# Queries, keys and values as three fp32r products each, with a new order of calls

**Profiler page.** The page is one execution under the profiler, slowest core; times in us unless marked ns, Lnnn a source line. Parts: engine busy times, 40 slices in busy tenths (PEclk is TensorE's granted clock), DMA queues, the critical chain, the costliest instruction groups (busy, mean ns, idle before and its releaser), DMA issues.

```text
span 259.1 us, 6502 instructions
## 1 busy us (share of the span) xinstructions
PE 248.4 (96%) x2192; PEld 230.7 (89%) x2192; DVE 147.7 (57%) x338; ACT 118.8 (46%) x250; POOL 89.6 (35%) x106
## 2 busy tenths in 40 slices
PE   8999998998989988999999999999999999999994
PEld 5777777787668886999999999999999999999993
DVE  0226998877535797556456456456456456455444
ACT  1033554758335823654454444444444445445430
POOL 1516442525001423652332332332332332332440
PEclk9999999999999999999999999999999999999999
DMA  7960002003300000596356456346336356352002
GB/s 234 370 249 25 22 25 62 9 0 69 105 3 0 3 1 10 192 321 184 111 140 180 110 138 182 110 140 177 113 131 185 114 136 165 129 139 62 1 0 94
DMA packets 13684, 28.75 MB, mean 111 GB/s; under 512 B 1445, under 2 KB 3909, under 8 KB 13669
## 3 DMA queue, kind: packets, MB, share of 16 engines
q1 hardware_dynamic: 12068, 26.39, 34.1%
q10 hardware_dynamic: 1601, 2.16, 2.5%
HBM read 27.26 MB, written 0.68 MB: 108 GB/s over the span
## 4 chain that ended last, share of the span: by engine, by line
PE 84%; DVE 9%; ACT 3%; issue 2%; POOL 1%; DVEq 0%; ACTq 0%
PE ps L502 39%; PE ps L518 20%; PE ps L379 5%; PE ps L365 3%; PE ps L403 3%; PE ps L449 2%; PE ps L374 2%; PE ps L481 2%; PE ps L330 2%; PE ps L352 1%; PE ps L468 1%; DVE ke L744 1%; ACT L1047 1%; PE ps L415 1%; DVE st_mx L781 1%
## 5 line engine op out<-in xcount | busy, mean ns | idle before, releaser
L1319 POOL TENSOR_TENSOR ac<-gu,cb 128x296 f32<-128x296 f32 x68 | 58.9, 868 | 107.0 <-DVE gu L840 101.3
L502 PE MATMUL ps<-xhi,whi 128*128 128x296 f32 x272 | 81.3, 299 | 1.3 <-DVE gu L840 1.3
L502 PE MATMUL ps<-xlo,whi 128*128 128x296 f32 x272 | 81.2, 298 | 0.0
L502 PE MATMUL ps<-xhi,wlo 128*128 128x296 f32 x272 | 81.0, 298 | 0.0
L840 DVE TENSOR_TENSOR gu<-sg,ps 128x296 f32<-128x296 f32 x68 | 31.2, 459 | 49.3 <-ACT sg L1119 48.2
L1119 ACT ACTIVATE sg<-ps 128x296 f32<-128x296 f32 x68 | 28.4, 417 | 56.2 <-PE ps L502 55.1
L502 PEld LDWEIGHTS ps<-xhi,whi 128*128 128x128 f32 x272 | 51.2, 188 | 2.3 <-issue 2.2
L502 PEld LDWEIGHTS ps<-xlo,whi 128*128 128x128 f32 x272 | 51.2, 188 | 0.0
L502 PEld LDWEIGHTS ps<-xhi,wlo 128*128 128x128 f32 x272 | 51.1, 188 | 0.0
L833 DVE TENSOR_TENSOR wlo<-wst,whi 128x768 fp32r<-128x768 f32 x30 | 29.3, 977 | 24.8 <-ACT whi L1114 24.8
L518 PE MATMUL ps<-ahi,whi 128*128 128x296 f32 x136 | 40.8, 300 | 0.0
(11 more groups left out here) (104 smaller groups left out, 263.9 us busy)
## 6 DMA issues: line engine op xcount, KB each, us to landing
wst<-wexp SPq DMA_DIRECT2D x34, 384.0 KB, 4.1
cb<-combine SPq DMA_DIRECT2D x31, 296.0 KB, 3.7
wat<-wattn SPq DMA_DIRECT2D x4, 256.0 KB, 8.1
em<-emb ACTq DMA_DIRECT2D x3, 272.0 KB, 4.7
em<-emb SPq DMA_DIRECT2D x3, 272.0 KB, 5.0
ve<-rel_v ACTq DMA_DIRECT2D x1, 592.0 KB
out<-oT SPq DMA_DIRECT2D x2, 296.0 KB, 2.4
ve<-vt SPq DMA_DIRECT2D x4, 128.0 KB
```

The costliest lines, as they stand in the source:

```text
L502: mm = nc.tensor.matmul(ps[:, 2 * pair + mat, 0:TH], w[:, slot, a:a + 128], x[:, m, half(t)], start=(k == 0), stop=(k == 3 * MC - 1))
L1319: nc.gpsimd.tensor_tensor(ac[:, r, :], gu[:, r if place is None else place, :], cb[:, slot, half(t)], ALU.mult).then_inc(act_ready, 1)
```

**Old kernel.**

| | us |
|---|---|
| median of 3 executions | 263.6 (262.85 to 264.1) |
| the profiled execution, its own time | 261.44 |
| its span in the trace | 259.1 |
| TensorE (PE) busy | 248.4 (96%) |
| VectorE (DVE) busy | 147.7 (57%) |
| ScalarE (ACT) busy | 118.8 (46%) |
| GpSimd (POOL) busy | 89.6 (35%) |

**Task.**

```python
h = tok(x)                                  # patches @ W.T + b, class token, positions
xc = layernorm(h)                           # (h - mean) / sqrt(var + eps)
q, k, v = xc @ w_q.T, xc @ w_k.T, xc @ w_v.T
q, k = rotary(q), rotary(k)                 # 16 heads of 16
s = (q / 4) @ k.T + rel_term(q)             # causal, softmax
h = h + (softmax(s) @ v + rel_term(attn)) @ w_o.T
h = h + moe(layernorm(h))                   # 32 experts, top 8 by groups, 2 shared experts
```

**Patch.** Two tiles, `wah` and `wal`, hold the high and low parts of the weights of queries, keys and values; `xhi` and `xlo` hold those of `dT`. ScalarE makes the high parts, GpSimd the low part of the weights, VectorE the low part of `dT`. Each product becomes three fp32r products. The calls of all four engines are put in another order.

```diff
+        wah = sb("wah", [128, 3, MC, D], F32R, attn)
+        wal = sb("wal", [128, 3, MC, D], F32R, attn)
             def query_key(t, mat, s):
-                pe.wait_ge(wat_in[mat], 16)
-                pe.wait_ge(d_ready, t + 1)
+                pe.wait_ge(wah_ready, mat + 1)
+                pe.wait_ge(wal_ready, mat + 1)
+                pe.wait_ge(dhi_ready, t + 1)
+                pe.wait_ge(dlo_ready, t + 1)
...
                 for m in range(MC):
-                    mm = nc.tensor.matmul(ps[:, bank + s, 0:TH],
-                                          wat[:, mat, m, s * 128:(s + 1) * 128], dT[:, m, half(t)],
-                                          start=(m == 0), stop=(m == MC - 1))
+                    for k, (w, x) in enumerate(((wah, xhi), (wah, xlo), (wal, xhi))):
+                        mm = nc.tensor.matmul(ps[:, bank + s, 0:TH],
+                                              w[:, mat, m, s * 128:(s + 1) * 128], x[:, m, half(t)],
+                                              start=(m == 0 and k == 0), stop=(m == MC - 1 and k == 2))
             def values(g, j):
...
                     for m in range(MC):
-                        mm = nc.tensor.matmul(
-                            ps[0:PAIR, VALUE_BANKS[g] + j, (i % 2) * D:(i % 2 + 1) * D],
-                            dT[:, m, a:a + PAIR], wat[:, 2, m, :], start=(m == 0), stop=(m == MC - 1))
+                        for k, (x, w) in enumerate(((xhi, wah), (xhi, wal), (xlo, wah))):
+                            mm = nc.tensor.matmul(
+                                ps[0:PAIR, VALUE_BANKS[g] + j, (i % 2) * D:(i % 2 + 1) * D],
+                                x[:, m, a:a + PAIR], w[:, 2, m, :],
+                                start=(m == 0 and k == 0), stop=(m == MC - 1 and k == 2))
# TensorE, order of the start
             embed(1, 0)
+            mean(0, 0)
             embed(1, 1)
-            mean(0, 0)
             embed(1, 2)
+            variance(0, 0)
             embed(1, 3)
-            variance(0, 0)
+            query_key(0, 0, 0)
+            query_key(0, 0, 1)
+            spread_rs(0, 0)
             embed(1, 4)
             embed(1, 5)
-            spread_rs(0, 0)
-            query_key(0, 0, 0)
-            query_key(0, 0, 1)
+            query_key(0, 1, 0)
             mean(0, 1)
-            query_key(0, 1, 0)
...
# VectorE
+            def centred_low(t):
+                dve.wait_ge(dhi_ready, t + 1)
+                nc.vector.tensor_tensor(xlo[:, :, half(t)], dT[:, :, half(t)],
+                                        xhi[:, :, half(t)].bitcast(F32), ALU.subtract).then_inc(dlo_ready, 1)
             centre(0, 0)
+            centred_low(0)
             deviation(0, 0)
...
# ScalarE
+            def centred_high(t):
+                act.wait_ge(d_ready, t + 1)
+                nc.scalar.copy(xhi[:, :, half(t)], dT[:, :, half(t)]).then_inc(dhi_ready, 1)
+            def matrix_high(mat):
+                act.wait_ge(wat_in[mat], 16)
+                nc.scalar.copy(wah[:, mat, :, :], wat[:, mat, :, :]).then_inc(wah_ready, 1)
             act.wait_ge(cst_in, 16)
-            load_table(0, ACT.Sqrt)
+            matrix_high(0)
+            split_high(0, 0)
+            matrix_high(1)
             squares(0, 0)
+            centred_high(0)
             root(0, 0)
-            split_high(0, 0)
+            copy_rst(0)
             split_high(1, 1)
...
             score_copy(0, 0, 0)
+            load_table(0, ACT.Sqrt)
+            load_table(1, ACT.Exp)
             score_copy(0, 0, 1)
...
# GpSimd
+            def matrix_low(mat):
+                pool.wait_ge(wah_ready, mat + 1)
+                nc.gpsimd.tensor_tensor(wal[:, mat, :, :], wat[:, mat, :, :], wah[:, mat, :, :].bitcast(F32),
+                                        ALU.subtract).then_inc(wal_ready, 1)
+            matrix_low(0)
+            matrix_low(1)
             split_low(0)
-            split_low(1)
             sine(0, 0)
             sine(0, 1)
+            matrix_low(2)
+            split_low(1)
             sine(1, 0)
             sine(1, 1)
-            split_low(2)
             probabilities(0, 0)
...
             probabilities(1, 3)
+            split_low(2)
+            split_low(3)
```

More of the change, by code:

```diff
@@ L181, in build @@
         rst_ready, xn_ready, table_ready = sem("rst_ready"), sem("xn_ready"), sem("table_ready")
+        wah_ready, wal_ready = sem("wah_ready"), sem("wal_ready")
+        dhi_ready, dlo_ready = sem("dhi_ready"), sem("dlo_ready")
         qk_done = sem("qk_done")
@@ L420, in values @@
             def values(g, j):
-                pe.wait_ge(wat_in[2], 16)
-                pe.wait_ge(d_ready, g + 1)
+                pe.wait_ge(wah_ready, 3)
+                pe.wait_ge(wal_ready, 3)
+                pe.wait_ge(dhi_ready, g + 1)
+                pe.wait_ge(dlo_ready, g + 1)
                 if g == 0:
@@ L580, in _ @@
             scores(0, 1, 0)
+            query_key(1, 1, 1)
             scores(0, 1, 1)
-            query_key(1, 1, 1)
+            values(0, 0)
             scores(0, 2, 0)
             scores(0, 2, 1)
-            values(0, 0)
+            values(0, 1)
             turn(0, 0)
-            values(0, 1)
             turn(0, 1)
@@ L592, in _ @@
             scores(1, 0, 1)
+            scores(1, 1, 0)
             flip(0, 0)
             flip(0, 1)
-            scores(1, 1, 0)
             flip(0, 2)
+            scores(1, 1, 1)
+            scores(1, 2, 0)
             flip(0, 3)
+            scores(1, 2, 1)
             values(1, 0)
-            scores(1, 1, 1)
             flip(0, 4)
+            turn(1, 0)
             flip(0, 5)
-            scores(1, 2, 0)
-            scores(1, 2, 1)
+            turn(1, 1)
             flip(0, 6)
+            turn(1, 2)
             flip(0, 7)
-            turn(1, 0)
+            values(1, 1)
             flip(0, 8)
-            turn(1, 1)
-            turn(1, 2)
-            values(1, 1)
             turn(1, 3)
@@ L615, in _ @@
             context(0, 0)
+            context(0, 1)
             flip(1, 2)
             flip(1, 3)
-            context(0, 1)
+            project(0)
             flip(1, 4)
             flip(1, 5)
+            mean(1, 0)
             flip(1, 6)
             flip(1, 7)
-            project(0)
             flip(1, 8)
             flip(1, 9)
-            mean(1, 0)
+            variance(1, 0)
             context(1, 0)
             context(1, 1)
-            variance(1, 0)
+            spread_rs(1, 0)
             project(1)
-            spread_rs(1, 0)
             mean(1, 1)
+            gate_up(0, 0, 0, 0, None)
+            variance(1, 1)
+            gate_up(1, 1, 0, 1, None)
+            spread_rs(1, 1)
             logits(0)
[L634 to L638, removed]
             logits(1)
@@ L641, in _ @@
             gate_up(3, 3, 0, 1, 2)
+            keep_clock(TAIL_FILL // 2, 7)
+            down(0, 0, 0, 0, start=True)
             gate_up(0, 0, 1, 0, 3)
@@ L644, in _ @@
             gate_up(2, 2, 1, 0, 5)
-            down(0, 0, 0, 0, start=True)
             down(1, 1, 1, 0)
@@ L908, in _ @@
             centre(0, 0)
+            centred_low(0)
             deviation(0, 0)
+            shuffle(0, 0)
+            tables(0)
+            cosine(0, 0)
             embed(1)
-            tables(0)
-            shuffle(0, 0)
-            cosine(0, 0)
+            rotated_queries(0)
+            spread_even(0)
             centre(0, 1)
-            rotated_queries(0)
             shuffle(0, 1)
-            spread_even(0)
+            centred_low(1)
+            cosine(0, 1)
             deviation(0, 1)
-            cosine(0, 1)
             rotated_keys(0)
-            shuffle(1, 0)
             tables(1)
@@ L924, in _ @@
             cosine(1, 0)
+            shuffle(1, 0)
             score_copy(0, 0, 1)
+            score_copy(0, 1, 0)
+            shuffle(1, 1)
             rotated_queries(1)
-            score_copy(0, 1, 0)
             score_copy(0, 1, 1)
-            spread_even(1)
-            shuffle(1, 1)
+            cosine(1, 1)
             score_copy(0, 2, 0)
             score_copy(0, 2, 1)
-            cosine(1, 1)
+            spread_even(1)
             rotated_keys(1)
             softmax_top(0, 0)
+            softmax_top(0, 1)
             softmax_bottom(0, 0)
-            softmax_top(0, 1)
             score_copy(1, 0, 0)
@@ L940, in _ @@
             softmax_top(0, 2)
+            score_copy(1, 0, 1)
+            score_copy(1, 1, 0)
+            softmax_bottom(0, 2)
+            score_copy(1, 1, 1)
             softmax_top(0, 3)
-            score_copy(1, 0, 1)
-            softmax_bottom(0, 2)
+            score_copy(1, 2, 0)
+            score_copy(1, 2, 1)
             flip_copy(0, 3)
             softmax_bottom(0, 3)
-            score_copy(1, 1, 0)
-            score_copy(1, 1, 1)
+            softmax_top(1, 0)
             flip_copy(0, 5)
[L949 to L952, removed]
             softmax_bottom(1, 0)
             softmax_top(1, 1)
```

(88 more changed lines are left out.)

**Predicted.** TensorE was taken as the first bound: 2.5 us off it, about 1.5 us off the VectorE stall and 1.5 us back at the start gave about 2.5 us off, 261.1 us, range 257.8 to 264.5.

**Effect.** Run time went up by 1.0%.

The changed kernel takes 265.74 us (median of 13 executions, 264.56 to 269.48) against 264.12 us for the kernel before. The ratio is 1.0102, with a 95% interval of 1.0067 to 1.0138: about 1% slower. It is taken over undisturbed executions alone, so it is not the quotient of the two medians.

The account below looks back on a forecast made before the run.

Parts of the forecast that it names:

- TensorE work removed, 2 to 3 us: Query, key and value products before the experts' loop: three fp32r products replace each fp32 one, taking 2 to 3 us off TensorE.
- VectorE stall of up to 1.6 us gone: Keys' addition, around 29 to 41 us: GpSimd's expert weight split moves behind the softmax, freeing up to 1.6 us of VectorE time.
- The subtraction for the low part of the input held by GpSimd: At the start, VectorE's SBUF-only subtraction, about 0.75 us, can be held by GpSimd's weight splits, delaying the first query.
- 1.5 us given back at the start: Before the first queries: new splits and squares held up by arriving expert weights idle TensorE 1 to 2 us, partly filled.
- The loads of ScalarE's function tables: At the start: function tables, no longer loaded in idle time, cost perhaps another 1 us.
- The loop of experts stays as it is.: In the experts' loop: nothing changes, so no term was given to it.
- The way to be slower, 265.5 us: High part, stalled subtraction and table load line up at the start, 3 to 4 us; VectorE bounds through the scores; slower 0.15.

**Why the prediction was wrong.**

The main cause of the slowdown is the place of two ScalarE calls in the new order, not the arithmetic. ScalarE's copy of the first expert's weights was put ahead of the squares of the centred input, and the high part of the fourth expert activation was put behind a weights copy that had to wait 2.88 us for its ring slot. With both calls moved back and nothing else, the kernel takes 258.4 us, ratio 0.9825 (0.9717 to 0.9933), where the changed kernel had 1.0102 (1.0067 to 1.0138). Either one alone gives 1.8 points (the start) and 1.1 points (the entry, where the two intervals overlap). With both moved back and fp32 products again, the span is 2.8 us longer, not shorter, so the loss does not come from the arithmetic.

Times on the chain at four places show where the loss arises (us, profiled executions; the one of the kernel before had a clock of 1.00, above the 14 later ones, so its column flatters it):

| | before | changed | changed, both calls moved back |
|---|---|---|---|
| first scores begin | 29.23 | 32.03 | 29.24 |
| routing weights are transposed | 101.07 | 99.99 | 97.67 |
| first down product of the loop | 107.27 | 110.95 | 103.87 |
| end of the span | 259.1 | 262.7 | 255.7 |

Point by point:

- *TensorE work removed, 2 to 3 us.* The direction was right and the size a little high. The lines of the products were busy 9.12 + 7.62 = 16.7 us before and 8.29 + 6.56 = 14.9 us after, 1.9 us less. Some of the saving reaches the end: with both calls moved back and fp32 products again the span was 258.5 us against 255.7 us, but 1.1 of these 2.8 us stand there before the first query, where a table load of ScalarE had moved onto the chain.
- *VectorE stall of up to 1.6 us gone.* Right. The second keys' addition takes 0.77 us where it took 2.38 us with GpSimd splitting expert weights beside it; that split now stands behind the softmax. Between the first scores and the transposing of the routing weights the changed kernel makes up 2.80 + 1.08 = 3.9 us on the kernel before. Most of this is the order's: with both calls moved back and fp32 products again that stretch takes 69.3 us, against 71.8 us in the kernel before and 68.0 us in the changed one. What the addition alone gives was not measured.
- *The subtraction for the low part of the input held by GpSimd.* Did not happen. It took 0.77 us at 18.86 us; it was GpSimd's weight split, begun at 18.95 us, that stretched from 1.83 to 2.37 us. The Trainium skill's "SBUF — State Buffer" (section "SBUF: two separate sides") says that the port pair the two engines share is locked by whichever instruction starts first, for its whole length (a VectorE instruction with two SBUF inputs against a GpSimd one that reads SBUF); the trace agrees, with those 0.54 us on the later one. At the entry to the loop it does not fit as plainly: there GpSimd's subtraction took 1.62 us for 0.82, though it began 0.01 us ahead of VectorE's.
- *1.5 us given back at the start.* This term was mis-sized. The prediction named the mechanism, squares held up by expert weights still arriving, and then gave it 1 to 2 us of TensorE idle time "partly filled". The transfer landed at 16.27 us and the centred input had been ready at 14.78 us; ScalarE copied these weights and one matrix first, so the squares began at 17.55 us, against 14.53 us with the call moved back. TensorE waited 3.8 us for squares in all, 2.4 us in one piece, and the first scores came 2.8 us late. With the call moved back 1.4 us of that wait stay, for the squares of the second half. The loads of ScalarE's function tables, which the prediction added on top, did not show as a loss: TensorE waits for none of them before the first scores, with the calls moved back or without.
- *"The loop of experts stays as it is."* This step failed. Inside the loop it holds: from the first down product to the end both kernels take 152 us. But the prediction went from the scores to the loop without looking at the entry, where ScalarE's order also changed. There TensorE waits 1.52 us for the low part of the fourth activation, and then runs about 6.8 us at half clock, which makes its pieces 3.2 us longer. That is 1.5 + 3.2 = 4.7 us, from 1.1 us ahead of the kernel before to 3.7 us behind it in the profiled executions. About 0.8 us of the wait is GpSimd's subtraction taking 1.62 us, beside a VectorE weight split that began 0.01 us after it, where the two before took 0.82 and 0.83 us. The prediction feared such a meeting of the two engines for the start; no run took its share here apart. Put into the kernel before by itself, this order of four calls gave a ratio of 1.0146 (1.0026 to 1.0265).
- *The way to be slower, 265.5 us.* Its time was near the measured 265.74 us by chance, as its mechanism was only half right: a late start, yes, but VectorE did not bound the scores, where TensorE was busy for 12.40 of 12.40 us. The saving was made there and spent at the entry to the loop.

The clock fell to 0.50, the lower of the engine's two levels (1.2 GHz), when TensorE had waited 0.78 us and, after 0.69 us of transposes, another 1.52 us. The Trainium skill's "TensorE: Matmul & The Clock Gate" (section "What's actually happening") says that the gate follows how busy the engine has been of late and lets through half the pulses when it has idled; the trace agrees, with half the pulses granted from about 102.1 to 109.0 us.

One thing stays open. With the call at the entry moved back alone, the clock still fell there in the profiled execution, behind a wait of 1.22 us for the routing weights; with both calls moved back, and in the kernel before, waits of 1.24 and 1.29 us at the same place had no fall behind them. What decides between these was not tried, so it is not settled how the loss at the entry would divide between wait and clock in another execution.

**What to carry to other kernels.**

When a change reorders the calls of an in-order engine, read each call that moved ahead of another against what it waits for: a copy for a late consumer, put ahead of a call for an early one, hands its transfer's landing time to the critical path (here 3 us at 16 us). Follow the reorder to the last place where it touches the path, not only to the stage that the change is about. Price a wait of a busy TensorE with the matmuls behind it: behind 1.5 us of wait the matmuls at half clock cost another 3.2 us.

**What the runs showed of the hardware.**

Four executions of the kernel with both calls moved back had mean granted clocks of 0.987 to 0.997 and took 257.47 to 260.94 us, the lower clock going with the longer time. Waits of nearly the same length, 1.2 to 1.3 us, were followed by a half clock in one kernel and not in others, and in one execution the clock fell 1.7 us after a wait of 0.83 us. Three fp32r products of 296 columns took 0.41 us where one fp32 product took 0.51 us; with 256 columns twelve took 1.55 us, 0.39 us for three, against 0.43 us. A GpSimd subtraction of 128x296 elements took 1.62 us beside a VectorE subtraction begun 0.01 us later, which took its usual 0.95 us; without that neighbour it took 0.82 us.
